# Attention and mixture-of-experts block: casts of Q on ScalarE, first tiles interleaved, fewer idle products, another end

## The edit

- **Casts.** For all tiles below SOON = 16, that is all of them, ScalarE does Q's two casts, the first within `k_first` ahead of K's, the second within `k_third` ahead of K's second. VectorE's `first` and `third` keep the sum and the subtraction.
- **Order of the first batches.** LAGS = (8, 12): the second tile of batch 0 follows the first by 8 quarters, that of batch 1 by 12. FRONT0, FRONT1, FRONT, BACK and ORDER get new numbers. START is -24. The mean of the weights stands behind the second tile's `f_dev`. The transfers of constants stand behind tile 3's K instead of tile 1's.
- **Idle products.** 12 ahead of the mean, 34 behind the fourth projection, 14 behind the first `early`, 6 behind the first `late`; none behind the others.
- **End.** The last two tiles: VectorE subtracts the mean right behind the statistics and then, with the power from GpSimd, multiplies and adds to x in one instruction; GpSimd's addition and the normalization of these tiles go.
- The router's places (`choose` 8) stand one chunk earlier.

```diff
-START = -18
+START = -24
+LAGS = (8, 12)
 LAG = 16
 EARLY = 55
+SOON = 16
-WARM = (12, 36, 3)
+WARM = {"mean": (0, 12), "f_qkv": (3, 34), "early": (0, 14), "late": (0, 6)}
...
-ORDER = "x a 2 b d l s0 s1 m0 s2 w v V t m1 m2 m3 s3 T W"
+ORDER = "x a 2 b d l s1 s0 m0 s2 w m1 v t V m2 m3 s3 T W"
...
-            for stages, lag in (((FRONT0, FRONT1)[b] if b < 2 else FRONT, LAG), (BACK, 16)):
+            for stages, lag in (((FRONT0, FRONT1)[b] if b < 2 else FRONT, LAGS[b] if b < 2 else LAG), (BACK, 16)):
...
+                            if out[-1] == ("f_dev", 1):
+                                out.append(("mean", 0))
-
-    out.append(("mean", 0))
...
-            def idle(n):
-
-                for _ in range(n):
+            def idle(s):
+
+                i, n = WARM[s[0]]
+                for _ in range(n if s[1] == i else 0):
                     mm(bank(7, 256, 384), mean[:, :], mean[:, :], True)
...
                     e.wait_ge(r_r, i + 1)
                     e.wait_ge(zero, 4)
+                    if i < SOON:
+                        e.wait_ge(d_q[T], 16 * (i // 2))
+                        copy(Q[:, :, 0:3, :], R[:, 0:32, :].unsqueeze(2).broadcast_to([P, 32, 3, 8])).then_inc(q_1, 1)
                     e.wait_ge(d_k[T], 16 * (i // 2))
...
+                    if i < SOON:
+                        e.wait_ge(q_2, i + 1)
+                        copy(Q[:, :, 3:5, :], Rt[:, 0:32, :].unsqueeze(2).broadcast_to([P, 32, 2, 8])).then_inc(q_3, 1)
                     e.wait_ge(k_2, i + 1)
...
-                e.wait_ge(d_q[T], 16 * (i // 2))
-                eng.tensor_copy(Q[:, :, 0:3, :], R[:, 0:32, :].unsqueeze(2).broadcast_to([P, 32, 3, 8])).then_inc(q_1, 1)
+                if i >= SOON:
+                    e.wait_ge(d_q[T], 16 * (i // 2))
+                    eng.tensor_copy(Q[:, :, 0:3, :], R[:, 0:32, :].unsqueeze(2).broadcast_to([P, 32, 3, 8])).then_inc(q_1, 1)
...
-                eng.tensor_copy(Q[:, :, 3:5, :], Rt[:, 0:32, :].unsqueeze(2).broadcast_to([P, 32, 2, 8])).then_inc(q_3, 1)
+                if i >= SOON:
+                    eng.tensor_copy(Q[:, :, 3:5, :], Rt[:, 0:32, :].unsqueeze(2).broadcast_to([P, 32, 2, 8])).then_inc(q_3, 1)
...
                     eng.bn_aggr(MV[:, i, :], BN[:, i, :]).then_inc(o_mv, 1)
+                    if i >= NT - 2:
+                        e.wait_ge(o_mv, i + 1)
+                        eng.tensor_scalar(ACC[:, i, :], ACC[:, i, :], MV[:, i, 0:1], None, ALU.subtract, ALU.bypass).then_inc(l_acc, 1)
                 elif what == "finish":
                     e.wait_ge(o_rs, i + 1)
-                    normed(ACC[:, i, :], ACC[:, i, :], i).then_inc(o_n, 1)
-                    if i == NT - 1:
-                        e.wait_ge(o_n, i + 1)
-                        e.wait_ge(o_y, i)
-                        eng.tensor_tensor(X1[:, i, :], X1[:, i, :], ACC[:, i, :], ALU.add).then_inc(o_y, 1)
+                    if i < NT - 2:
+                        normed(ACC[:, i, :], ACC[:, i, :], i).then_inc(o_n, 1)
+                    else:
+                        e.wait_ge(l_acc, i - NT + 7)
+                        eng.scalar_tensor_tensor(out=X1[:, i, :], in0=ACC[:, i, :], scalar=RS[:, i:i + 1], in1=X1[:, i, :],
+                                                 op0=ALU.mult, op1=ALU.add).then_inc(o_z, 1)
...
-                elif what == "finish" and i < NT - 1:
+                elif what == "finish" and i < NT - 2:
...
-                    if i == 1:
+                    if i == 3:
                         constants()
```

## The program it belongs to

```python
x = x + _layernorm(attn(_layernorm(x)))      # 32 heads of 8, 8 KV heads, rotary, causal
x = x + _layernorm(ffn(_layernorm(x)))       # router over 8 experts, top 2, plus 2 shared experts

# attn
q = _apply_rope(q, cos, sin); k = _apply_rope(k, cos, sin)
scores = jnp.einsum('bkgtd,bksd->bkgts', qg, k) / jnp.sqrt(hd)      # causal mask
ctx = jnp.einsum('bkgts,bksd->bkgtd', jax.nn.softmax(scores), v)
out = ctx @ Wo + b_out
# ffn
comb = top-2 weights of sigmoid(xt @ w_router.T), normalized
out  = sum over experts of comb * ((silu(xt @ wg.T) * (xt @ wu.T)) @ wd.T) + the same of the shared experts
```

## The kernel as it stood

| what | value |
|---|---|
| median of 3 runs | 692.31 us (690.59 to 696.47) |
| the profiled execution | 693.63 us, its span 691.9 us |
| busy share: TensorE, VectorE, ScalarE, GpSimd | 93%, 79%, 58%, 47% |
| granted clock of TensorE over the span | 0.97 |
| first exponential, last exponential | 48.29 us, 259.6 us |
| TensorE without a gap in the dense chunks | 293 to 347 us |
| the last outputs' issues, end of span | 686.92 to 689.19 us, 691.9 us |

### Profiler output for the unedited kernel

One profiled execution on the slowest core, in us unless ns is written; L12 is line 12 of the kernel. 1 busy time (PEld: TensorE's weight loads), 2 busy tenths in 40 slices (PEclk: granted clock), 3 DMA queues, 4 the chain that ended last, 5 costly groups with the idle time before them and its releaser, 6 DMA issues.

```text
span 691.9 us, 15192 instructions
## 1 busy us (share of the span) xinstructions
PE 644.2 (93%) x5878; PEld 516.2 (75%) x5878; DVE 548.7 (79%) x1083; ACT 398.1 (58%) x750; POOL 328.6 (47%) x520
## 2 busy tenths in 40 slices
PE   8797899999999989999989999999999999959994
PEld 7553455555555546888888999999999999848883
DVE  5789999999997853478868888888888887329895
ACT  2225567776767795542347877777778776302230
POOL 3124566776665673100275464545554510446754
PEclk9788999999999999999999999999999999989998
DMA  3943553446442000000366786877776870221211
GB/s 105 193 78 55 106 86 64 94 88 159 115 66 56 12 18 16 17 1 1 115 217 215 267 268 221 263 225 266 265 231 225 267 254 24 62 77 52 87 57 50
DMA packets 79671, 87.10 MB, mean 126 GB/s; under 512 B 54352, under 2 KB 69072, under 8 KB 79600
## 3 DMA queue, kind: packets, MB, share of 16 engines
q0 software_dynamic: 11872, 54.53, 23.9%
q1 hardware_dynamic: 67456, 31.21, 19.3%
q10 hardware_dynamic: 272, 0.39, 0.2%
HBM read 63.83 MB, written 9.31 MB: 106 GB/s over the span
## 4 chain that ended last, share of the span: by engine, by line
PE 68%; DVE 19%; issue 4%; POOL 2%; ACT 2%; another core or an unknown queue 2%; DMA 1%; SPq 1%; POOLq 0%; DVEq 0%; ACTq 0%
PE PS L537 65%; DVE NM L1021 5%; DVE NM L1017 3%; PE PS L548 1%; DVE QC L988 1%; PE PS L743 1%; DVE RR L984 1%; ACT PF L878 1%; DVE WL L1305 1%; POOL RS L1378 1%; DVE QC L1000 1%; DVE X L1286 1%; DVE QC L1002 1%; DVE RA L977 1%
## 5 line engine op out<-in xcount | busy, mean ns | idle before, releaser
L1226 DVE TENSOR_TENSOR HF<-SS,PS 128x256 f32<-128x256 f32 (+2 forms) x141 | 68.7, 487 | 82.5 <-ACT SS L924 35.6
L1305 DVE TENSOR_TENSOR WL<-RAW,WH 128x768 fp32r<-128x768 f32 x125 | 118.3, 957 | 7.8 <-ACT WH L839 6.8
L924 ACT ACTIVATE SS<-PS 128x256 f32<-128x256 f32 (+2 forms) x141 | 62.0, 439 | 97.5 <-PE PS L537 69.8
L537 PE MATMUL PS<-WH,HH 128*128 128x256 f32 x355 | 103.9, 293 | 8.4 <-ACT HH L839 6.7
L1435 POOL TENSOR_SCALAR_AFFINE_SELECT PF<-PF 128x512 f32<-128x512 f32 x128 | 84.5, 683 | 57.1 <-ACT PF L878 56.6
L878 ACT ACTIVATE PF<-PS 128x1536 f32<-128x1536 f32 x64 | 92.7, 1448 | 31.5 <-PE PS L537 30.2
L839 ACT ACTIVATE WH<-RAW 128x768 fp32r<-128x768 f32 x125 | 103.4, 842 | 0.0
L839 ACT ACTIVATE HH<-HF 128x256 fp32r<-128x256 f32 (+1 forms) x120 | 58.0, 484 | 74.5 <-DVE HF L1226 69.5
L537 PE MATMUL PS<-WL,HH 128*128 128x256 f32 x355 | 100.8, 284 | 0.0
L537 PE MATMUL PS<-WH,HL 128*128 128x256 f32 x355 | 100.8, 284 | 0.0
L537 PE MATMUL PS<-XGH,WH 128*128 128x256 f32 x320 | 90.4, 282 | 1.7 <-DVE WL L1305 1.0
(11 more groups left out here) (202 smaller groups left out, 1432.9 us busy)
## 6 DMA issues: line engine op xcount, KB each, us to landing
ys<-YO SPq DMA_DIRECT2D x16, 256.0 KB
RAW<-in_wsh SPq DMA_DIRECT2D x4, 768.0 KB, 4.9
XT<-in_xt SPq DMA_DIRECT2D x8, 256.0 KB, 3.6
X<-in_x SPq DMA_DIRECT2D x8, 256.0 KB, 3.7
xn<-YY SPq DMA_DIRECT2D x16, 128.0 KB, 1.7
out<-X SPq DMA_DIRECT2D x16, 128.0 KB
ys<-YO SPq DMA_DIRECT2D x7, 128.0 KB
RAW<-in_wsh SPq DMA_DIRECT2D x2, 384.0 KB, 4.7
```

The source lines that it names most:

```text
L537: return eng.matmul(o, l, r, start=start, stop=stop, skip_group_check=True)
L924: eng.activation(ss, both(i, bank(b))[0], ACT.Silu).then_inc(free[b] if dense(i) else silu, 1)
L1226: eng.tensor_tensor(hf, ss, both(c, bank(b))[1], ALU.mult).then_inc(free[b], 1)
L1305: eng.tensor_tensor(WL[q % 2][:, c], RAW[raw_of(q)][:, c], WH[q % 2][:, c].bitcast(F32), ALU.subtract).then_inc(w_lo, 1)
```

## A guess before measuring

VectorE was taken as the bound of two thirds of attention, with TensorE next. Terms 4.2 + 4.2 + 3.5 + 1.6 + 0 + 0.5 = 14.0 us, from the median 692.31, gave 678.3 us, within about 673 to 683 (chance 0.64).

## On the chip

The edit saved 2.7% of the run time.

The changed kernel takes 672.96 us (median of 10 runs, 672.20 to 674.04); the kernel before, timed beside it, 691.77 us (687.66 to 696.47). The ratio is 0.9729, 95% interval 0.9703 to 0.9755: 18.8 us less, where 14.0 were forecast. The profiled execution took 673.69 us, its span is 672.0.

A forecast was written before the change was run, and what follows sets the result against it.

The forecast's parts named there:

- Casts: Attention: casts on ScalarE at 0.84 and 0.63 us gain 4.2, 3.5 and 1.6 us in three successive stretches from 49 us.
- the other edits: nothing: Order of slots, later steps behind attention, router places: rows move within a TensorE-bound stretch, gain nothing, at most 1 us.
- (b): Attention: VectorE waits for each cast longer than it cast itself, 2.0 us more a tile, about 711.5 us; chance 0.06.
- (a): Attention: casts delay exponentials in every period with a tile, steady gains shrink to about 3, about 684.5 us; chance 0.14.
- (d): TensorE bounds everything from 49 us, so only front and tail gain, 687.6 us; chance 0.07.
- (c): TensorE's low clock stays beyond the first groups; four or five slow steps cost 7 us, time 685; chance 0.09.
- The rule quoted against the edit: Cheap elementwise work belongs on VectorE, not ScalarE; by it alone the casts add 0.38 us a tile, 6 us.
- Interleaving: First tiles: tile 1's K lands about as before, first maxima start near 28 us; taken at 0, between +1 and -1.
- Idle products: 28 to 49 us: removing them behind six of seven "late" groups, with casts there, gains 4.2 us, at least 2.0.
- My own sign for "wrong": The prediction is wrong if TensorE's granted clock is 0.5 for more than 15 us after 30 us.
- Tail: Kernel's end: GpSimd makes two additions instead of three, VectorE two fused operations; gain 0.5 us, between 0.3 and 0.7.
- The dense and routed stages move with the end of attention: Stages behind attention hold the same instructions in both kernels, so they only shift with attention's end.

The follow-up runs named there:

- before_again: The kernel before, unedited, profiled a second time: 689.65 us.
- less_before: The kernel before with 33 instead of 36 idle products in TensorE's first hole: 691.15 us, its runs in two groups.
- late_cast: The changed kernel with one number back at -61 instead of -64, the later tiles' second half of casts on ScalarE: 681.70 us, ratio 0.9837.
- casts_placed: The kernel before with the two casts on ScalarE and the later tiles' second cast at -64 instead of -61: 680.74 us, ratio 0.9857.
- old_idle: The changed kernel with the old idle products (36 in the first hole, 3 behind each of the first seven second groups of scores): 683.58 us.
- casts_only: The kernel before with one edit, the two casts of each tile's queries on ScalarE: 689.73 us, ratio 0.998.
- gathers_apart: more_after with GpSimd's gathers of results for tiles 2 to 7 held back: 671.51 us, ratio 0.9729.
- more_after: The changed kernel with 37 instead of 34 idle products behind the fourth projection: 681.60 us, ratio 0.9865.

## Looking back

### Why the prediction came near, and which steps failed

**Casts: right in price and mechanism, by a place that I didn't price.** 0.84 and 0.63 us were the prices. (The two maxima behind which the second cast hides are 0.69 + 1.21 = 1.9 us by their rows, not 1.8; nothing hung on it.) From step 16 to 44 the gain is 95.97 - 92.26 = 3.7 us (forecast 3.5), a period 92.26 / 7 = 13.2 us as forecast. Steps 0 to 16 gained 5.2 (4.2), from 57.89 to 52.70; before_again has 56.59 there, so the surplus lies within the scatter. Steps 44 to 48 gained 2.8 (1.6), from 14.98 to 12.20, and more than half of that is luck: TensorE's wait for the divided context fell only from 1.35 to 0.88 us, but the low clock behind it is gone. In less_before, with the casts on VectorE and the same wait of 1.35 us, these steps took 13.40 us, and the clock didn't fall:

```profile
200.00:210.00 10.00, 8.48 (x131) 5.20 (x130) 8.77 (x17) 7.65 (x15) 6.51 (x15) 1.00 0.46 93
```

So the clock's part comes and goes without the casts. From 107 to 200 us no wait of VectorE for a cast is left; TensorE's longest for the divided context is 0.9 us, not the 0.6 promised. The step that failed is "the other edits: nothing". It priced the second cast at its new place without asking what the old place would have cost, and looked for the other edits only in a busy stretch behind attention; late_cast shows 8.7 us of span for this one number. Rival (b) was the right fear: with the cast at its old place VectorE waits 1.36 us each time. Rivals (a) and (d) fall with the steps of casts_placed, which gain 11.5 us by the casts and their place alone; (c) falls with the granted clock from 49 us on (0.95, then 1.00). The rule quoted against the edit, from the Trainium skill ("ScalarE: Activation LUTs", Rules for kernel authors), names `relu`, `max`, `min`, `add` and `mul` and a speed in bf16; these casts read fp32. It describes the price and not the outcome: the trace agrees that ScalarE is slower (0.84 against 0.58 us), and yet casts_placed is faster than the kernel before, ratio 0.9857.

**Interleaving: nothing gained or lost, as forecast.** Transposes were issued at 15.44, 18.51, 19.80 and 22.61 us (forecast 15.0, 18.2, 20.1, 22.0 to 23.0), the first maxima came at 28.54, and old_idle against casts_placed gives 0.4 us, within the scatter of two traces.

**Idle products: mis-sized.** The packet of 1.65 us that the reading rests on is one of the three longest; of the seven, one took 1.38 and three 0.94 us. 4.2 us were taken, with 2.0 as the floor "if the low clock holds throughout". It did hold, from 33.9 to 50.9 us, and the first exponential gained 1.4 us in this trace, less than the floor; the other traces with the new idle products have 45.74 to 46.58, so 1.7 to 2.6. The eighth group's maxima stand at 46.96, not at 45: 2.2 us gained there. My own sign for "wrong", a clock of 0.5 for over 15 us after 30 us, came true. The products had been in VectorE's way (2.4 us in old_idle), and seem to have held the clock up as well: with them it is 0.79 from 34 to 51 us, without them 0.50. They don't settle it alone, as casts_only has them and 0.50. The Trainium skill ("TensorE: Matmul & The Clock Gate", Part 1) calls the low level the default and says that activity releases it. The trace agrees only in part: TensorE's rows are busy for 14.62 of the 17 us, and the low level held.

**Tail: mis-sized.** 0.17 us instead of 0.5 (9.94 against 9.77 in the traces). GpSimd's reciprocal roots stand in the chain in front of the last addition in both kernels. That addition now ends 6.18 us behind TensorE's last product instead of 6.87, but the four outputs' issue ends 7.50 us behind it instead of 7.22.

**Missed altogether: the stop.** "The dense and routed stages move with the end of attention" is the sentence that failed. The row of 12.34 us stood in the chain of the kernel before, and I didn't price it because no edit was near. It gave 9.1 us, and 2.5 were lost at the router. What decides it, as far as shown: a dense row of gathers (gathers_apart), and something that three idle products at 23 us can move (more_after). The place of TensorE's block is argued for it, not shown: it goes with the stop in all 14 traces, but so does the start of the gathers. The numbers are: block at 9.4 or 9.5, 28.8 to 31.7 us between the gates, or 23.8 with the gathers apart; block at 5.8 or 5.9, 21.2 to 22.9. What sets the block, and what holds back VectorE and ScalarE in the stop, stays open.

By its sum the forecast was 5.3 us too high. Without the stop and the router's loss (-9.1, +2.5) the changed kernel would have taken about 680, so the attention stage was forecast well, partly by errors that cancel (front 2.8 us too much, steps 2.5 too little). That the measured gain, 18.8 us, exceeds the 18.5 of all terms at their best is luck: the stop, which the sum didn't have, makes the difference.

### What to carry to other kernels

Work moved to another engine has to be placed in that engine's order too: ask what stands ahead of it there and what that waits for. Price every long wait on the chain of the kernel before, in stages that the change doesn't touch as well, above all one with no visible cause, since a few instructions far ahead can add or remove it. Before an edit is credited with a gain, take the trace apart by milestones, and repeat it with an edit that should do nothing, and with none.

### What was not expected of the hardware

Instructions come in blocks of 16 KB. On the page of the changed kernel the queue for them, 47 packets and 0.77 MB, is:

```profile
q8 instruction: 47, 0.77, 0.5%
```

The Trainium skill ("Runtime: NRT & Kernel Launch", Instruction fetch mechanics) states blocks of 16 KiB, 256 instructions, which the sequencer fetches through a DMA queue of its own, at a cost that is mostly hidden. The size agrees. By that figure 47 blocks hold an estimated 12,032 instructions, near TensorE's 5872 products and 5872 weight loads, and so I take the queue for TensorE's. Whether the cost is hidden was not measured block by block; beside 16 gathers, mostly issued one each 1.25 us, the place of a block went with 7.6 to 10.5 us over the shortest trace. No run here shows how.

A copy of 768 columns to 16 bits on ScalarE is no cheaper than one to 32 bits: 0.84 to 0.85 us against 842 ns.
